# Relative attention: the diagonal-block matmul replaced by a 64th bucket, with a new order of steps

## The diff under test

The sum of the probabilities below the diagonal inside the own block becomes one more bucket. GpSimd multiplies the untransposed probabilities by a lower mask, VectorE sums the 128 columns of each head into column 0 of `bins`, and the row of `bins_w` for it, formerly set to zero, holds its weight. The `lower` matmul, its weights `v_step` and their set-up go. The skewed load of `bins` brings 63 columns instead of 64. `mask` now waits for the exponentials instead of the copies of the transposes, `exp` waits for `mask` of two tiles before, and `bins_T` for the sums. The order lists are new (the copies of `probs_T` on VectorE go from 5 to 4 in a unit), the next batch's rows are split one chunk at a time, and their load is issued at the head of a batch's first unit.

```diff
 RELATIVE_ORDER = [
-    ("scores", 0), ("o_T", 0), ("probs_T", 0), ("probs_T", 1), ("o_T", 1), ("y", 0), ("y_T", 0), ("values", 0), ("probs_T", 2), ("s_pos", 0), ("lower", 0), ("probs_T", 3), ("s_neg", 0),
-    ("scores", 1), ("band", 0), ("band", 1), ("probs_T", 4), ("probs_T", 5), ("g_pos", 0), ("values", 1), ("probs_T", 6), ("lower", 1), ("probs_T", 7), ("x_T", 0), ("y", 1), ("y_T", 1),
-    ("bins_T", 0), ("bins_T", 1), ("v", 0), ("x_T", 1),
-    ("scores", 2), ("probs_T", 8), ("probs_T", 9), ("values", 2), ("probs_T", 10), ("bins", 0), ("lower", 2), ("probs_T", 11), ("q", 0), ("out", 0), ("logits", 0),
-    ("scores", 3), ("probs_T", 12), ("probs_T", 13), ("g_low", 0), ("values", 3), ("probs_T", 14), ("g_up", 0), ("lower", 3), ("probs_T", 15), ("k", 0),
+    ("scores", 0), ("probs_T", 0), ("probs_T", 1), ("s_pos", 0), ("probs_T", 2), ("values", 0), ("y_T", 0), ("o_T", 0), ("y", 0), ("probs_T", 3),
+    ("probs_T", 4), ("s_neg", 0), ("bins_T", 0),
+    ("scores", 1), ("o_T", 1), ("band", 0), ("band", 1), ("g_pos", 0), ("probs_T", 5), ("values", 1), ("probs_T", 6), ("y_T", 1), ("v", 0),
+    ("bins_T", 1), ("x_T", 0), ("probs_T", 7),
+    ("scores", 2), ("x_T", 1), ("probs_T", 8), ("probs_T", 9), ("bins", 0), ("values", 2), ("probs_T", 10), ("probs_T", 11), ("logits", 0), ("y", 1),
+    ("probs_T", 12), ("out", 0), ("g_low", 0),
+    ("scores", 3), ("probs_T", 13), ("q", 0), ("values", 3), ("g_up", 0), ("probs_T", 14), ("probs_T", 15), ("k", 0),
 ]
 RELATIVE_SCALAR_ORDER = [
...
+    ("probs_T", 0), ("probs_T", 1),
+    ("exp", 0), ("probs_T", 2), ("o_T", 0), ("y_T", 0), ("exp", 1), ("bins_T", 0), ("o_T", 1), ("band", 0), ("band", 1),
+    ("exp", 2), ("g_pos", 0), ("exp", 3), ("y_T", 1), ("x_T", 0), ("x", 0), ("bins_T", 1), ("probs_T", 7), ("x_T", 1), ("probs_T", 8), ("probs_T", 9),
+    ("exp", 4), ("probs_T", 10), ("probs_T", 11), ("exp", 5), ("x", 1), ("probs_T", 12), ("gate_exp", 0), ("g_low", 0), ("probs_T", 13), ("q", 0),
+    ("exp", 6), ("exp", 7), ("probs_T", 14), ("probs_T", 15), ("k", 0),
 ]
 RELATIVE_VECTOR_ORDER = [
...
+    ("in_norm", 0),
+    ("max", 0), ("s_pos", 0), ("max", 1), ("y", 0), ("probs_T", 3), ("probs_T", 4), ("below", 0), ("s_neg", 0),
+    ("max", 2), ("max", 3), ("probs_T", 5), ("probs_T", 6), ("o", 0), ("v", 0), ("x", 0),
+    ("max", 4), ("bins", 0), ("max", 5), ("below", 1), ("in_stats", 0), ("y", 1), ("x", 1), ("logits", 0), ("y_stats", 0),
+    ("max", 6), ("out", 0), ("max", 7), ("g_up", 0), ("y_norm", 0), ("below", 2), ("below", 3), ("gate_end", 0),
 ]
...
-                skewed = bass.AP(src.tensor, src.offset, [[W4 + 1, P], [WIN, HG], [1, XB]])
-                sp.dma_start(bins[:, g % 2, t, :, :], skewed).then_inc(bins_in[t % 2], 16)
+                skewed = bass.AP(src.tensor, src.offset + 1, [[W4 + 1, P], [WIN, HG], [1, XB - 1]])
+                sp.dma_start(bins[:, g % 2, t, :, 1:XB], skewed).then_inc(bins_in[t % 2], 16)
...
             def unit(b, g):
+                if has_step(b, g, "in_stats", 0):
+                    load_x(b + 1)
...
-                if has_step(b, g, "in_stats", 0):
-                    load_x(b + 1)
...
-                    pe.wait_ge(emptied, section(b, g, "s_neg") + 1)
+                    for kind_of in ("s_pos", "s_neg"):
+                        pe.wait_ge(emptied, section(b, g, kind_of) + 1)
...
+                    pe.wait_ge(belowed, NT * u + 2 * k + 2)
...
-            def lower(b, g, t):
-                pe.wait_ge(masked, tile_number(b, g, t) + 1)
-                for h in range(HG):
-                    last = nc.tensor.matmul(ps_o[32 * h:32 * h + 32, t * P:(t + 1) * P], v_step[:, g, h, :], below[:, t % 2, h, :],
-                                            start=False, stop=True, skip_group_check=True)
-                last.then_inc(lowered, 1)
...
+                    act.wait_ge(masked, n - 1)
...
-                wait_copied(pool, b, g, "probs_T", range(HG * t, HG * t + HG))
+                hold(pool, exped, HG * n + HG, held)
                 if not (isinstance(n, int) and n < 2):
-                    pool.wait_ge(lowered, n - 1)
-                nc.gpsimd.tensor_tensor(below[:, t % 2, :, :], probT[:, t % 2, :, t * P:(t + 1) * P],
-                                        upper[:, :].unsqueeze(1).to_broadcast([P, HG, P]), ALU.mult).then_inc(masked, 1)
+                    pool.wait_ge(belowed, n - 1)
+                nc.gpsimd.tensor_tensor(below[:, t % 2, :, :], prob[:, t % 2, :, 32 + t * P:32 + (t + 1) * P],
+                                        under[:, :].unsqueeze(1).to_broadcast([P, HG, P]), ALU.mult).then_inc(masked, 1)
...
-            for x in (0, 64):
-                ch.mark(nc.vector.memset(bins_w[x:x + 1, :, :, :], 0.0))
...
+            def under_sum(b, g, t):
+                dve.wait_ge(masked, tile_number(b, g, t) + 1)
+                nc.vector.reduce_sum(bins[:, g % 2, t, :, 0:1], below[:, t % 2, :, :], AX.X).then_inc(belowed, 1)
```

More of the change, by code:

```diff
@@ L1587 @@
+    ("scores", 2), ("x_T", 1), ("probs_T", 8), ("probs_T", 9), ("bins", 0), ("values", 2), ("probs_T", 10), ("probs_T", 11), ("logits", 0), ("y", 1),
+    ("probs_T", 12), ("out", 0), ("g_low", 0),
+    ("scores", 3), ("probs_T", 13), ("q", 0), ("values", 3), ("g_up", 0), ("probs_T", 14), ("probs_T", 15), ("k", 0),
 ]
 RELATIVE_SCALAR_ORDER = [
-    ("o_T", 0), ("probs_T", 0), ("probs_T", 1), ("o_T", 1), ("y_T", 0), ("exp", 0), ("exp", 1), ("probs_T", 2),
-    ("band", 0), ("band", 1), ("probs_T", 4), ("probs_T", 5), ("g_pos", 0), ("exp", 2), ("exp", 3), ("x_T", 0), ("y_T", 1), ("bins_T", 0), ("bins_T", 1), ("x_T", 1), ("x", 0),
@@ L1591 @@
-    ("probs_T", 8), ("probs_T", 9), ("exp", 4), ("exp", 5), ("probs_T", 10),
-    ("q", 0), ("probs_T", 12), ("probs_T", 13), ("g_low", 0), ("exp", 6), ("exp", 7), ("gate_exp", 0), ("probs_T", 14), ("k", 0),
+    ("probs_T", 0), ("probs_T", 1),
+    ("exp", 0), ("probs_T", 2), ("o_T", 0), ("y_T", 0), ("exp", 1), ("bins_T", 0), ("o_T", 1), ("band", 0), ("band", 1),
+    ("exp", 2), ("g_pos", 0), ("exp", 3), ("y_T", 1), ("x_T", 0), ("x", 0), ("bins_T", 1), ("probs_T", 7), ("x_T", 1), ("probs_T", 8), ("probs_T", 9),
@@ L1593 @@
+    ("exp", 4), ("probs_T", 10), ("probs_T", 11), ("exp", 5), ("x", 1), ("probs_T", 12), ("gate_exp", 0), ("g_low", 0), ("probs_T", 13), ("q", 0),
+    ("exp", 6), ("exp", 7), ("probs_T", 14), ("probs_T", 15), ("k", 0),
 ]
 RELATIVE_VECTOR_ORDER = [
-    ("max", 0), ("max", 1), ("in_norm", 0), ("y", 0), ("s_pos", 0), ("probs_T", 3), ("s_neg", 0),
-    ("max", 2), ("max", 3), ("probs_T", 6), ("probs_T", 7), ("o", 0), ("y", 1), ("v", 0), ("y_stats", 0),
-    ("max", 4), ("max", 5), ("x", 0), ("bins", 0), ("probs_T", 11), ("out", 0), ("y_norm", 0), ("logits", 0),
@@ L1598 @@
-    ("max", 6), ("max", 7), ("g_up", 0), ("in_stats", 0), ("gate_end", 0), ("probs_T", 15),
+    ("in_norm", 0),
[3 more added lines that the diff above has]
+    ("max", 6), ("out", 0), ("max", 7), ("g_up", 0), ("y_norm", 0), ("below", 2), ("below", 3), ("gate_end", 0),
@@ L1632, in has_step @@
         return 0 <= u + LEAD[kind] < NG * B
-    lag = {"probs_T": 1, "mask": 1, "values": 2, "lower": 2, "home": 1}.get(kind)
+    lag = {"probs_T": 1, "mask": 1, "below": 1, "values": 2, "home": 1}.get(kind)
     tile = {"probs_T": k // HG}.get(kind, k)
@@ L1641, in relative_steps @@
     return [step for step in order if has_step(b, g, *step)]
-PAST_STEPS = [("probs_T", h) for h in range(HG)] + [("values", 0), ("lower", 0), ("values", 1), ("lower", 1), ("bins_T", 0), ("bins_T", 1), ("bins", 0), ("out", 0),
+PAST_STEPS = [("probs_T", h) for h in range(HG)] + [("values", 0), ("values", 1), ("bins_T", 0), ("bins_T", 1), ("bins", 0), ("out", 0),
               ("o_T", 0), ("o_T", 1), ("y", 0), ("y", 1), ("y_T", 0), ("y_T", 1), ("logits", 0)]
@@ L1707, in relative_stage @@
         ident = s.sb("ident", [P, P])
-        upper = s.sb("upper", [P, P])
+        under = s.sb("under", [P, P])
         iota = s.sb("iota", [P, P])
@@ L1714, in relative_stage @@
         vbase = s.sb("vbase", [P, 2, C])
-        v_step = s.sb("v_step", [P, NG, HG, 32])
         scale = s.sb("scale", [P, 4])
@@ L1821, in relative_stage @@
         valued = s.sem("valued")
-        lowered = s.sem("lowered")
+        belowed = s.sem("belowed")
         prob_out = [s.sem(f"prob_out{i}") for i in range(2)]
@@ L1826, in relative_stage @@
         first_loads = ((ident, const["ident"]), (whole_table, table_d), (rows, rows_d), (whole_base, base_d))
-        small_loads = ((upper, const["upper"]), (iota, const["iota"]), (number, const["token"]), (scale, const["row_scale"]),
+        small_loads = ((under, const["lower"]), (iota, const["iota"]), (number, const["token"]), (scale, const["row_scale"]),
                        (bins_w, bins_d), (bins_b, bins_base_d), (vbase, vbase_d))
@@ L2161, in values @@
                         last = nc.tensor.matmul(ps_o[32 * h:32 * h + 32, t * P:(t + 1) * P], v[:, g, 0 if c < t else 1, c, h, :],
```

(71 more changed lines are left out.)

## What the kernel has to compute

```python
def rp_bucket(N):                     # 63 buckets, half = 31
    rel = jnp.arange(N)[None, :] - jnp.arange(N)[:, None]
    return jnp.clip(rel, -half, half) + half
def attn_a(x):                        # x is (8, 512, 256), normed
    q, k, v = split(x @ w_qkv.T); q = q * scale
    attn = einsum('bhid,bhjd->bhij', q, k)
    attn = attn + take(einsum('bhid,hdm->bhim', q, rpe_k_table), idx)
    attn = attn + swap(take(einsum('bhjd,hdm->bhjm', k * scale, rpe_q_table), idx))
    attn = softmax(attn, axis=-1)
    out = einsum('bhij,bhjd->bhid', attn, v)
    S = segment_sum(attn over keys, by rp_bucket)      # 63 sums for each query
    out = out + einsum('inbh,hnd->bhid', S, rpe_v_table)
    return out @ w_proj.T + b_proj
x = x + attn_a(layernorm(x)); ...
```

## Where the time went without the edit

| | before |
|---|---|
| time, median of 3 (range) | 3750.69 us (3747.32 to 3763.75) |
| profiled execution | 3757.48 us, span 3755.7 us |
| TensorE (PE) busy | 3502.7 us, 93% |
| VectorE (DVE) busy | 2412.5 us, 64% |
| ScalarE (ACT) busy | 1810.0 us, 48% |
| GpSimd (POOL) busy | 1191.9 us, 32% |
| GpSimd `below` multiply | 128 of 1282 ns |

### One profiled run, no edit

How to read it: one execution, slowest core, us unless ns; L and a number is a source line. 1 busy time by engine, 2 the same in 40 slices (tenths; PEclk the granted TensorE clock), 3 DMA queues, 4 the chain that set the end, 5 groups by cost and what they waited for, 6 DMA issues and landing times. The chain is left out here.

```text
span 3755.7 us, 92006 instructions
## 1 busy us (share of the span) xinstructions
PE 3502.7 (93%) x32996; PEld 2695.3 (72%) x32996; DVE 2412.5 (64%) x5317; ACT 1810.0 (48%) x3730; POOL 1191.9 (32%) x1135
## 2 busy tenths in 40 slices
PE   6999999999998799999995999999999798999998
PEld 3666666666665678888884777667667587888887
DVE  3666766766766666676753666666666566676664
ACT  1665665665665234444442554455455433444443
POOL 0222222222222262332321433334333345233332
PEclk7999999999999899999996999999999899999999
DMA  4566565565554323443422000000000123343441
GB/s 157 164 175 165 162 181 156 164 173 166 170 161 129 133 78 126 134 115 108 134 57 80 17 18 21 19 21 18 18 19 21 59 98 111 112 124 111 123 122 30
DMA packets 348611, 389.79 MB, mean 104 GB/s; under 512 B 155313, under 2 KB 292145, under 8 KB 334769
## 3 DMA queue, kind: packets, MB, share of 16 engines
q1 hardware_dynamic: 323634, 350.92, 29.9%
q0 software_dynamic: 24576, 33.57, 5.4%
HBM read 246.70 MB, written 137.69 MB: 102 GB/s over the span
## 5 line engine op out<-in xcount | busy, mean ns | idle before, releaser
L2335 POOL TENSOR_TENSOR a_below<-a_probT,a_upper 128x512 f32<-128x512 f32 x128 | 164.0, 1282 | 739.0 <-DVE a_probT L2535 548.3
L1431 POOL TENSOR_TENSOR b_prob<-b_prob,b_rinv 128x512 f32<-128x512 f32 (+1 forms) x256 | 237.9, 934 | 382.0 <-DVE b_rinv L1492 381.8
L2270 ACT ACTIVATE a_prob<-a_ps_s,a_low 128x512 f32<-128x512 f32 x512 | 318.6, 692 | 53.5 <-DVE a_low L2555 53.2
L2119 PE MATMUL a_ps_p<-a_ident,a_prob 128*128 128x128 f32 x2048 | 315.1, 287 | 13.2 <-ACT a_band L2247 9.2
L2555 DVE TENSOR_REDUCE a_low<-a_ps_s 128x2 f32<-128x1024 f32 x256 | 313.4, 1224 | 8.8
L1369 ACT ACTIVATE b_prob<-b_score,b_low 128x256 f32<-128x256 f32 (+1 forms) x512 | 241.6, 474 | 124.6 <-DVE b_low L1487 122.7
L2119 PEld LDWEIGHTS a_ps_p<-a_ident,a_prob 128*128 128x128 f32 x2048 | 221.5, 143 | 101.4 <-issue 75.6
L2243 ACT COPY a_probT<-a_ps_p 128x512 f32<-128x512 f32 x352 | 195.3, 590 | 170.5 <-PE a_ps_p L2119 169.9
L197 ACT ACTIVATE g_gelu<-g_ps_g 128x512 f32<-128x512 f32 x160 | 95.7, 598 | 360.5 <-PE g_ps_u L171 360.5
L197 ACT ACTIVATE f_gelu<-f_ps_g 128x512 f32<-128x512 f32 x160 | 95.7, 598 | 360.5 <-PE f_ps_u L171 360.5
L213 DVE TENSOR_TENSOR f_raw<-f_gelu,f_ps_u 128x512 f32<-128x512 f32 x160 | 109.9, 687 | 189.1 <-ACT f_gelu L197 188.5
(11 more groups left out here) (409 smaller groups left out, 10238.4 us busy)
## 6 DMA issues: line engine op xcount, KB each, us to landing
a_win<-band SPq DMA_DIRECT2D x128, 384.0 KB, 5.8
prob<-a_prob SPq DMA_DIRECT2D x128, 384.0 KB, 3.4
shift<-a_gbias SPq DMA_DIRECT2D x64, 256.0 KB, 2.1
a_shifted<-shift SPq DMA_DIRECT2D x256, 64.0 KB, 2.1
a_bins<-prob SPq DMA_DIRECT2D x128, 128.0 KB, 3.6
f_gT<-in_WgT SPq DMA_DIRECT2D x16, 1024.0 KB, 5.5
f_uT<-in_WuT SPq DMA_DIRECT2D x16, 1024.0 KB, 6.3
f_dT<-in_WdT SPq DMA_DIRECT2D x16, 1024.0 KB, 4.9
```

The costliest lines, as they stand in the source:

```text
L1431: nc.gpsimd.tensor_tensor(part, part, by_row, ALU.mult).then_inc(divided, 1)
L2119: last = nc.tensor.transpose(bank[:, c * P:(c + 1) * P], prob[:, t % 2, h, 32 + c * P:32 + (c + 1) * P], ident[:, :])
L2270: nc.scalar.activation(prob[:, t % 2, h, 32:32 + T], ps_s[pair][:, r, :], ACT.Exp, bias=low[:, h:h + 1]).then_inc(exped, 1)
L2335: nc.gpsimd.tensor_tensor(below[:, t % 2, :, :], probT[:, t % 2, :, t * P:(t + 1) * P], upper[:, :].unsqueeze(1).to_broadcast([P, HG, P]), ...
```

## On the chip

Faster: a run takes 2.5% less time than it did.

| | before | after |
|---|---|---|
| time, median (range) | 3752.02 us (3747.32 to 3763.75) | 3661.76 us (3657.22 to 3668.09) |
| ratio, 95% interval | | 0.9754 (0.9735 to 0.9774) |
| profiled execution, its span | 3757.48, 3755.7 us | 3657.22, 3655.1 us |
| TensorE busy | 3502.7 us | 3404.5 us |
| VectorE busy | 2412.5 us | 2468.9 us |

The change took 90 us off. It took them where it acts: the first load of the next layer's weights (`f_gT`) is issued at 1238.55 us in the execution profiled before and at 1148.10 after. These two executions are 100 us apart; the other 10 lie behind the stage, and single executions of the kernel before differ by as much (3747.32 to 3763.75).

The account below looks back on a forecast made before the run. The prediction took TensorE as the bound in the changed stage, busy 143.49 of 150 us. It summed 3750.7 - 45 (matmul removed) - 15 (new order) = 3690 us, with a range of 3652 to 3727 us.

Parts of the forecast that it names:

- What leaves TensorE's list leaves the time: In the changed stage TensorE is the bound, so removed work shortens the time as long as no new wait appears.
- The order, booked at 15 us: New step order on TensorE: removes idle time, some 50 us in the stage, against some new short waits; net gain 15 us.
- The wait ahead of `q`: TensorE's `q` matmul waits 16.3 us in 800 for VectorE to empty `bins` from the shared bank; other work now lies between.
- The new waits before scores: `s_pos` and `bins` between a tile's two maxima delay the exponentials; slack a fraction of a us, some short waits before `scores`.
- the slow case: Longer VectorE chain between scores and exponentials: TensorE waits 0.7 us in each of 128 tiles, about 3795 us; slower: chance 0.06.
- The VectorE sum: Added sum over 512 columns per tile: 0.65 us each, about 83 us over the stage; VectorE stays off the bound, costing nothing.
- The term of 45: One `lower` matmul removed from TensorE for each of 128 tiles, 0.35 us each: 45 us saved.

## Review

### Why the direction was right and two of its three steps were not

The main cause of the 90 us is the new order of the steps: by itself it is worth 52, and only in that order did taking out the matmul give most of its time. With the new order and the matmul kept the kernel took 3702.7 us, 52 less than before; with the bucket in place of the matmul and the old order it took 3754.3, no less than before (ratio 0.9991, 0.9972 to 1.0011); with both it takes 3661.8.

- **"What leaves TensorE's list leaves the time": this step failed.** TensorE was busy 96% of the stretch of 31 units (of 32), so the prediction booked 45 us for the 128 matmuls that go. The size was right: with them alone deleted, TensorE's busy time fell by 47.5 us there. But the time fell to 3746.5 us only (ratio 0.9982, 0.9961 to 1.0003), and TensorE's idle time rose by 41.9. In three of four places the matmul stood between two fills, steps whose product goes to the one shared PSUM bank `ps_w`, and the second must wait until VectorE has emptied the first, some 0.9 us. The matmul and one transposition had filled that wait. Without the matmul the second fill started no sooner, as on one timeline (1.81 us from `s_pos` to `s_neg` with and without it): 31.7 of the 41.9 us arose at these three places. A step that stands in the shadow of a wait costs next to nothing, however busy its engine looks.
- **In the new order most of the matmul's time did come.** From the new order with the matmul kept to the changed kernel it was 41 us (3702.7 to 3661.8). That this is so near the 45 is in part coincidence: in the profiled executions only 25.9 of it lie in the 31 units, and 12.7 ahead of the first, where 2.1 are set-up that is gone and the rest is a clock that stood at its lower level for longer. In the units that ran at full clock in both, a unit is 1.15 us shorter, of the 1.4 that its four matmuls hold. There at least two transpositions stand between the same fills, and TensorE's recorded waits for VectorE before `q`, `k` and `s_neg` are 0.7 us in all, where they are 54.4 with the matmul deleted in the old order.
- **The order, booked at 15 us, gave 52.** It was mis-sized by more than three times. The prediction counted only recorded idle time, 50 us in all, and expected part of it back. The wait ahead of `q` (18.3 us) went, as it said. But of the 54 us that the 31 units gained by the order alone, 15 were idle time and 39 busy time: about 15 by the granted clock (0.98 to 1.00, an estimate), the other 24 by steps that hold TensorE for less at the same clock. Part of these look like the same bank waits, booked as busy; for the rest the cause stays open.
- **The new waits before scores were small.** `s_pos` and `bins` between the maxima were to delay the exponentials; TensorE's waits for them before scores rose from 1.6 to 5.1 us in 31 units. This was also the mechanism of the slow case, 0.7 us in each tile, which did not come.
- **The VectorE sum costs little.** It was put at 0.65 us and takes 0.676; VectorE went from 68% to 79% of the stretch, where 75% was forecast. In the old order the kernels with the sums and without them, both without the matmul, are 7.8 us apart (3754.3 and 3746.5), within the intervals.
- **The sum:** 60 us were forecast and 90 came. The term of 45 came out near its size, but only because the order was new as well and with 12.7 us ahead of the first unit that the term did not mean, and the term for the order was 52 and not 15.

That bank waits, and not the chain of maxima and exponentials, take the matmul's time in the old order is shown by moving three of the `values` steps to between those fills, with the matmul left out: the waits there fell from 54.4 to 23.9 us. That moving three steps is not enough is shown by the same kernel, which took 3737.0 us, since some 30 us of waits arose between the fills and transpositions that `values` had kept apart. Which of the new list's moves are needed was not tried one by one, nor were the rows split by chunk, the place of their load and GpSimd's order tried apart from the lists; moving the load alone, behind the first bias load, changed nothing (3661.8 us).

### What to carry to other kernels

Before you book the removal of a step on a saturated engine that works through a fixed list, look at what its neighbours wait for: if the steps on either side share a buffer that another engine must empty, the removed time can come back as a wait. Lay the order out so that between two uses of one PSUM bank there is more work than the bank's turnaround (here 0.7 to 0.9 us for 128x512), for all banks at once; here, moving a step into one gap uncovered the gap that it had covered. Test an order and a removal in all four combinations, since their gains do not add.

### What the runs showed of the hardware that was not expected

- A step's price on TensorE depends on the step behind it: the same four transpositions hold it for 0.59 us ahead of a 128x32 tile and for 0.49 ahead of a 128x512 matmul on the whole array.
- In the changed kernel the first units of batches 2 to 6 take 33.8 to 37.6 us, those of batches 1 and 7 31.0 and 31.4. Those five are entered by a turn of the loop over the batches on every engine but TensorE, whose list is unrolled. At one turn SyncE issued no DMA for 6.3 us and ScalarE stood 2.85 us with nothing recorded that it waited for; in the kernel before the same units take 33.6 to 35.0 us against 33.2. The Trainium skill ("Runtime: NRT & Kernel Launch", Instruction fetch mechanics) says that a taken branch to a target outside the fetch window forces a fetch of it and a stall; the places agree, but no run took the loop away, so whether that is the cause stays open. The five units are 27 us longer together than five like that of batch 1, and 21 us where the row load is moved behind the bias load.
